# The last visit of the last token block in two halves of 256 tokens, with the expert steps spread over its half units

## The edit

The last visit (group 2 of the hidden tiles, token block 3) gets eight half units of 256 tokens in the place of four units: first its four hidden tiles on tokens 0 to 255, then on tokens 256 to 511, so there are 44 units and not 40. The steps of experts 0, 1 and 2 are put at the units listed in `EXPERT_AT`; those of block 2 now end within the loop. The first two tiles of block 3 are added, normalised and turned in the loop, the other two after it; the last store is one of two tiles no longer, but two of one tile. The core of the diff:

```diff
-UNITS1 = [(h, b, i) for h, tiles in enumerate(GROUPS1) for b in range(4) for i in tiles]
+UNITS1 = [(h, b, i, part) for h, tiles in enumerate(GROUPS1) for b in range(4)
+          for part in ((0, 1) if (h, b) == (2, 3) else (None,)) for i in tiles]
+EXPERT_AT = ((29, 30, 31, 32, 33), (33, 34, 35, 36, 37), (37, 39, 41, 42, 43))
...
+def unit_cols(q):
+    return {None: slice(0, D), 0: slice(0, D // 2), 1: slice(D // 2, D)}[unit_part(q)]
+def unit_tiles(q):
+    return {None: range(4), 0: (0, 1), 1: (2, 3)}[unit_part(q)]
...
-        for j in range(0, NT, 2):
+        for j in range(0, NT - 2, 2):
             sp.wait_ge(self.s_y, j + 2)
             sp.dma_start(self.out[j:j + 2].rearrange("a p n -> p a n"), self.X[:, j:j + 2, :]).then_inc(self.s_st, 16)
+        for j in (NT - 2, NT - 1):
+            sp.wait_ge(self.s_y, j + 1)
+            sp.dma_start(self.out[j], self.X[:, j, :]).then_inc(self.s_st, 16)
...
-            nc.scalar.activation(self.SG[:, u % 2, :], PB[0][:, :], ACT.Silu).then_inc(self.s_silu, 1)
+            nc.scalar.activation(self.SG[:, u % 2, c], PB[0][:, c], ACT.Silu).then_inc(self.s_silu, 1)
             for e in range(3):
-                if u == 29 + 4 * e:
+                if u == EXPERT_AT[e][0]:
                     for t in range(4):
                         norm(8 + e, t)
...
             split(QF1 + u, self.HF[:, u % 2, :], self.s_h, N0 + u + 1)
+            if u == 41:
+                norm(11, 0)
+                norm(11, 1)
+            if u == 42:
+                copy_turned(3, 0, 4)
+                copy_turned(3, 1, 5)
...
-        turned(2, 3, 2, slice(0, D))
-        for t in range(4):
-            norm(11, t)
-        for t in range(4):
-            copy_turned(3, t, 4 + t)
-        for pair in range(2):
-            keep(3, pair, 2 + pair)
-            weigh(slice(2 * pair, 2 * pair + 2), 4 + pair)
-        for pair in range(2):
-            turned(3, 4 + pair, 4 + pair, slice(2 * pair * P, (2 * pair + 2) * P))
+        keep(3, 0, 4)
+        norm(11, 2)
+        norm(11, 3)
+        weigh(slice(0, 2), 4)
+        copy_turned(3, 2, 6)
+        copy_turned(3, 3, 7)
+        turned(3, 4, 0, slice(0, 2 * P))
+        keep(3, 1, 6)
+        weigh(slice(2, 4), 5)
+        turned(3, 5, 1, slice(2 * P, 4 * P))
...
             if VISIT[QF1 + u - 1][3]:
-                add(QF1 + u - 1, range(4))
+                add(QF1 + u - 1, unit_tiles(QF1 + u - 1))
+            if u == 40:
+                stats(11, (0, 1))
+                moments(11, (0, 1), 0)
...
-        turned(2, 3, 2, slice(0, D))
-        for pair in range(2):
-            add(QF1 + N1 - 1, (2 * pair, 2 * pair + 1))
-            stats(11, (2 * pair, 2 * pair + 1))
-            moments(11, (2 * pair, 2 * pair + 1), pair)
-        for t in range(4):
-            result(2, t, (3, 2, 0, 1)[t])
-        for pair in range(2):
-            gates(3, (2 * pair, 2 * pair + 1), pair)
-        for pair in range(2):
-            turned(3, 4 + pair, 4 + pair, slice(2 * pair * P, (2 * pair + 2) * P))
-        for t in range(4):
-            result(3, t, (6, 7, 0, 1)[t])
+        add(QF1 + N1 - 1, (2, 3))
+        stats(11, (2, 3))
+        moments(11, (2, 3), 1)
+        gates(3, (0, 1), 0)
+        turned(3, 4, 0, slice(0, 2 * P))
+        result(3, 0, 2)
+        result(3, 1, 3)
+        gates(3, (2, 3), 1)
+        turned(3, 5, 1, slice(2 * P, 4 * P))
+        result(3, 2, 5)
+        result(3, 3, 7)
...
-                ins = three_pass(nc, PB[a][:, :], (self.GUH[i % 4][:, a, k, :], self.GUL[i % 4][:, a, k, :]),
-                                 (self.XTH[:, b, k, :], self.XTL[:, b, k, :]), k == 0, k == KT - 1)
+                ins = three_pass(nc, PB[a][:, c], (self.GUH[i % 4][:, a, k, :], self.GUL[i % 4][:, a, k, :]),
+                                 (self.XTH[:, b, k, c], self.XTL[:, b, k, c]), k == 0, k == KT - 1)
...
-            down(QF1 + u - 1)
+                if u == 42:
+                    pe.wait_ge(self.s_xa, 4 * 27 + a + 1)
+                    turn(11, a, 4 + a)
+            down(QF1 + u - 1, unit_tiles(QF1 + u - 1))
...
-        weighed(2, range(4), 3, 2)
-        down(QF1 + N1 - 1)
-        pe.wait_ge(self.s_htl, 3)
-        output(2, 0, 3)
-        output(2, 1, 2)
-        pe.wait_ge(self.s_silu, N0 + N1)
-        output(2, 2, 0)
-        pe.wait_ge(self.s_h, N0 + N1)
-        output(2, 3, 1)
-        for t in range(4):
+        pe.wait_ge(self.s_xhi, 4 * 11 + 2)
+        hidden(3, 0, 4)
+        hidden(3, 1, 4)
+        down(QF1 + N1 - 1, (2, 3))
+        for t in (2, 3):
             pe.wait_ge(self.s_xa, 4 * 27 + t + 1)
             turn(11, t, 4 + t)
-        pe.wait_ge(self.s_y, 12)
-        for t in range(4):
-            hidden(3, t, 2 + t // 2)
-        for pair in range(2):
-            pe.wait_ge(self.s_xhi, 4 * 11 + 4)
-            weighed(3, (2 * pair, 2 * pair + 1), 4 + pair, 4 + pair)
-        for pair in range(2):
-            pe.wait_ge(self.s_htl, 4 + pair)
-            for t in (2 * pair, 2 * pair + 1):
-                output(3, t, (6, 7, 0, 1)[t])
+        pe.wait_ge(self.s_silu, N0 + N1)
+        weighed(3, (0, 1), 4, 0)
+        pe.wait_ge(self.s_xhi, 4 * 11 + 4)
+        hidden(3, 2, 6)
+        hidden(3, 3, 6)
+        pe.wait_ge(self.s_htl, 4)
+        pe.wait_ge(self.s_y, 12)
+        output(3, 0, 2)
+        output(3, 1, 3)
+        pe.wait_ge(self.s_h, N0 + N1)
+        weighed(3, (2, 3), 5, 1)
+        pe.wait_ge(self.s_htl, 5)
+        output(3, 2, 5)
+        output(3, 3, 7)
```

More of the change, by code:

```diff
@@ L628, in visits @@
     v = 0
-    for base, groups in ((0, GROUPS0), (QT0, (tuple(range(G + 1)),)), (QF1, GROUPS1)):
+    for base, groups in ((0, GROUPS0), (QT0, (tuple(range(G + 1)),))):
         q = base
@@ L636, in visits, with unit_part @@
                 v += 1
-    return table
+    for u, (h, b, i, part) in enumerate(UNITS1):
+        table[QF1 + u] = (v + 4 * h + b, b, i == GROUPS1[h][0], i == GROUPS1[h][-1])
+    return table
+def unit_part(q):
+    return UNITS1[q - QF1][3] if q >= QF1 else None
+def unit_cols(q):
+    return {None: slice(0, D), 0: slice(0, D // 2), 1: slice(D // 2, D)}[unit_part(q)]
+def unit_tiles(q):
+    return {None: range(4), 0: (0, 1), 1: (2, 3)}[unit_part(q)]
 VISIT = visits()
@@ L698, in __init__ @@
         self.HL = at("HL", [P, 3, D], 162, F32R)
-        self.XT3 = [at(f"XT3_{e}", [P, 4, D], 8 * e) for e in range(4)]
+        self.XT3 = [at(f"XT3_{e}", [P, 4, D], (0, 8, 16, 8)[e]) for e in range(4)]
         self.HS = [at(f"HS{e}", [P, 4, E8 * R16 + E8], 32 + 8 * e) for e in range(4)]
@@ L791, in sync @@
             down(i, d["d1"], 21 + i)
-        for j in range(0, NT, 2):
+        for j in range(0, NT - 2, 2):
             sp.wait_ge(self.s_y, j + 2)
             sp.dma_start(self.out[j:j + 2].rearrange("a p n -> p a n"), self.X[:, j:j + 2, :]).then_inc(self.s_st, 16)
-        sp.wait_ge(self.s_st, 16 * NT // 2)
+        for j in (NT - 2, NT - 1):
+            sp.wait_ge(self.s_y, j + 1)
+            sp.dma_start(self.out[j], self.X[:, j, :]).then_inc(self.s_st, 16)
+        sp.wait_ge(self.s_st, 16 * (NT // 2 + 1))
     def gpsimd(self, pool, attention):
@@ L909, in split @@
                 act.wait_ge(self.s_dn, q - 2)
-            nc.scalar.copy(self.HH[:, q % 3, :], src).then_inc(self.s_hh, 1)
+            c = unit_cols(q)
+            nc.scalar.copy(self.HH[:, q % 3, c], src[:, c]).then_inc(self.s_hh, 1)
         def fuse(m):
@@ L1020, in scalar @@
         for u in range(N1):
+            c = unit_cols(QF1 + u)
             for e in range(3):
-                if u == 31 + 4 * e:
+                if u == EXPERT_AT[e][2]:
                     keep(e, 0, 2)
@@ L1028, in scalar @@
                 act.wait_ge(self.s_h, N0 + u - 1)
-            nc.scalar.activation(self.SG[:, u % 2, :], PB[0][:, :], ACT.Silu).then_inc(self.s_silu, 1)
+            nc.scalar.activation(self.SG[:, u % 2, c], PB[0][:, c], ACT.Silu).then_inc(self.s_silu, 1)
             for e in range(3):
-                if u == 29 + 4 * e:
+                if u == EXPERT_AT[e][0]:
                     for t in range(4):
                         norm(8 + e, t)
-                if u == 30 + 4 * e:
+                if u == EXPERT_AT[e][1]:
                     for t in range(4):
                         copy_turned(e, t, 2 + t % 2)
-                if u == 32 + 4 * e:
+                if u == EXPERT_AT[e][3]:
                     turned(e, e + 1, 2, slice(0, D))
             split(QF1 + u, self.HF[:, u % 2, :], self.s_h, N0 + u + 1)
+            if u == 41:
[4 more added lines that the diff above has]
+                copy_turned(3, 1, 5)
             for i, when in WEIGHT1_AT.items():
@@ L1102, in add @@
             for j in js:
-                if j < 3:
+                if unit_part(q) is not None and j % 2 == 0:
+                    dve.wait_ge(self.s_acc, 3 * v + j // 2 + 1)
+                elif unit_part(q) is None and j < 3:
                     dve.wait_ge(self.s_acc, 3 * v + j + 1)
```

(14 more changed lines are left out.)

## What the kernel has to compute

```python
# L1_attn on h = layernorm(x): a Taylor-like series plus a SwiGLU of 1248 hidden features
ffn_out = silu(h @ ffn_gate_w.T) * (h @ ffn_up_w.T) @ ffn_down_w.T
x = x + approx_out + ffn_out
# L1_ffn on the new x, no norm of its own: 8 experts of rank 16, top 2 of them
logits = flat @ router_w.T + router_b
topv, topi = top_k(softmax(logits), 2)
gates = topv / sum(topv)
h = einsum('nd,erd->ner', flat, A)
out = einsum('ner,eor->no', h * w[:, :, None], Bm) * SCALING
x = x + out
```

## Baseline

| what | before |
|---|---|
| median of three runs | 1395.42 us |
| the profiled execution, its own time | 1396.56 us |
| its span | 1394.8 us |
| TensorE busy | 1330.2 us (95%) |
| VectorE, ScalarE, GpSimd busy | 902.1 us (65%), 745.5 us (53%), 359.2 us (26%) |
| mean granted TensorE clock | 0.993 |
| granted clock in the last of 40 slices | 0.8 |
| chain that ended last: PE, DVE, ACT | 81%, 11%, 3% |

### One profiled run, no edit

One profiled execution on the slowest core, in us unless ns is written; L12 is line 12 of the kernel. 1 busy time (PEld: TensorE's weight loads), 2 busy tenths in 40 slices (PEclk: granted clock), 3 DMA queues, 4 the chain that ended last, 5 costly groups with the idle time before them and its releaser, 6 DMA issues.

```text
span 1394.8 us, 22295 instructions
## 1 busy us (share of the span) xinstructions
PE 1330.2 (95%) x8176; PEld 1105.2 (79%) x8176; DVE 902.1 (65%) x1641; ACT 745.5 (53%) x1512; POOL 359.2 (26%) x262
## 2 busy tenths in 40 slices
PE   4999999999999978999999999999999999999997
PEld 3788888888888856788788787787888888888885
DVE  6888887888888897766766877767523232223445
ACT  4776676777668687655656766642221121213332
POOL 4010100001010104666666776611120020110000
PEclk9999999999999999999999999999999999999998
DMA  3300000000000013100300310010010020000001
GB/s 143 106 1 2 1 0 0 0 0 0 0 0 0 1 48 109 44 1 5 117 0 23 108 46 1 16 46 23 23 46 1 1 68 0 23 1 0 31 31 61
DMA packets 15496, 39.24 MB, mean 28 GB/s; under 512 B 2241, under 2 KB 2625, under 8 KB 14913
## 3 DMA queue, kind: packets, MB, share of 16 engines
q1 hardware_dynamic: 15424, 38.30, 8.3%
HBM read 34.10 MB, written 4.19 MB: 27 GB/s over the span
## 4 chain that ended last, share of the span: by engine, by line
PE 81%; DVE 11%; ACT 3%; issue 2%; POOL 1%; DMA 0%; DVEq 0%; POOLq 0%; ACTq 0%
PE PB L63 17%; PE PB L65 17%; PE PB L64 17%; PE PB L1450 6%; PE PB L1452 6%; PE PB L550 5%; PE PB L513 3%; PE PB L565 2%; PE PB L538 2%; DVE tT L1091 1%; DVE X L1108 1%; PE PB L1322 1%; DVE taKTT L423 1%; DVE anmx L431 1%; PE PB L1411 1%
## 5 line engine op out<-in xcount | busy, mean ns | idle before, releaser
L1091 DVE SCALAR_TENSOR_TENSOR tT<-PB,tsgu,tT 128x512 f32<-128x512 f32 x224 | 157.7, 745 | 101.1 <-PE PB L1452 93.5
L814 POOL TENSOR_TENSOR tT<-tT 128x512 f32<-128x512 f32 x112 | 171.0, 1527 | 141.8 <-DVE tT L1091 141.8
L903 ACT ACTIVATE tT<-PB,tsgu 128x512 f32<-128x512 f32 x224 | 141.8, 685 | 114.6 <-PE PB L1452 108.0
L341 ACT ACTIVATE taPR<-PB,anmx 128x128 f32<-128x128 f32 (+1 forms) x512 | 174.0, 428 | 35.7 <-DVE anmx L431 33.3
L1450 PE MATMUL PB<-tXTH,tQ 128*128 128x512 f32 x448 | 177.5, 396 | 9.9 <-DVE tT L1091 7.6
L1452 PE MATMUL PB<-tXTL,tQ 128*128 128x512 f32 x448 | 174.9, 391 | 0.0
L280 POOL TENSOR_TENSOR taRA<-taRA,taRB 128x512 f32<-128x512 f32 x32 | 44.9, 1404 | 390.9 <-DVE taRB L406 390.9
L1286 DVE TENSOR_TENSOR tHF<-PB,tSG 128x512 f32<-128x512 f32 x40 | 27.7, 692 | 180.8 <-PE PB L65 180.8
L431 DVE TENSOR_REDUCE anmx<-PB 128x2 f32<-128x512 f32 (+1 forms) x192 | 128.3, 684 | 16.3 <-PE PB L533 9.0
L63 PE MATMUL PB<-tXTH,tGUH 128*128 128x512 f32 x320 | 125.4, 392 | 0.0
L65 PE MATMUL PB<-tXTH,tGUL 128*128 128x512 f32 x320 | 124.7, 390 | 0.0
(11 more groups left out here) (171 smaller groups left out, 3185.7 us busy)
## 6 DMA issues: line engine op xcount, KB each, us to landing
tRGI<-in_gu SPq DMA_DIRECT2D x14, 512.0 KB, 4.7
tRG<-in_gu SPq DMA_DIRECT2D x10, 512.0 KB, 3.5
X<-in_x SPq DMA_DIRECT2D x8, 512.0 KB, 3.4
out<-X SPq DMA_DIRECT2D x8, 512.0 KB, 2.8
tRDI<-in_d SPq DMA_DIRECT2D x14, 256.0 KB, 2.8
tSC<-in_sd SPq DMA_DIRECT2D x14, 256.0 KB, 4.0
X<-in_wqkvo SPq DMA_DIRECT2D x3, 1024.0 KB, 7.4
tRD<-in_d SPq DMA_DIRECT2D x10, 256.0 KB, 3.3
```

The lines of the kernel that those rows point to most:

```text
L341: ins = nc.scalar.activation(PR[:, j, h * w:(h + 1) * w], SC[j][:, h * w:(h + 1) * w], ACT.Exp, bias=nmx[:, j, h:h + 1])
L814: nc.gpsimd.tensor_tensor(t[:, 0, :], t[:, 0, :], t[:, 1, :], ALU.add).then_inc(self.s_sum, 1)
L903: nc.scalar.activation(self.T[:, m % 4, p, :], PB[k][:, :], ACT.Identity, scale=self.sgu[:, c:c + 1]).then_inc(self.s_ta, 1)
L1091: nc.vector.scalar_tensor_tensor(t, PB[k][:, :], self.sgu[:, c:c + 1], t, ALU.mult, ALU.add).then_inc(self.s_tv, 1)
```

## Expected

TensorE bounds the kernel up to the last down matmuls, then a chain on all engines. From 1367.21 us, 6.7 us of work and 3.4 of stalls give 1377.3; about 25 behind gives 1402, forecast 1401 us, range 1395.5 to 1405.

## Measured

The kernel now needs 0.78% more time.

The changed kernel took 1405.91 us (median of four runs, 1405.29 to 1406.87) beside 1395.19 us for the kernel before (now the median of four runs): a ratio of 1.0078, 95% interval 1.0063 to 1.0093. It is slower by 10.7 us.

What follows compares the result with a forecast made beforehand.

Steps and rivals of the forecast that it cites:

- The work moved into the loop: Before the last down matmuls end, TensorE gains 2.7 us of block 2 outputs, 0.9 turned tiles, 1.9 half router block.
- The half units: In the last visit, 192 matmuls of 256 columns cost about 1.2 us more than the 96 they replace.
- The waits: In the loop, 3.4 us of stalls: block 10 normalisations ahead of a split, block 2 gates and table loads before a Silu.
- The loop's end: Start of the tail at 1367.21 us moves to about 1373.9 by added TensorE work, then to 1377.3 with stalls.
- The part behind the loop: After the last down matmuls, two tiles in chained pairs take about 25 us instead of 27.6.
- the first pair's outputs and results: Behind the loop, after the second router pair and before the second gates: 2 us.
- the second pair's outputs: Behind the loop, after turning and before the last addition: 2.3 us.
- The store: Last step behind the loop, after the last addition: 3.2 us.
- the step from the sum to the time: Whole span: the sum of 1402 us taken as worst, about 1401 us as likeliest, since some stalls will overlap.
- the part taken off: Whole span: some stalls overlap, so likeliest about 1401 us instead of the sum of 1402.
- The rival: Half units hide all expert steps, tail at full clock takes some 20 us: 1394 us; within 0.2% 0.22, faster 0.10.

## Review

### Why the prediction was right in direction and too small

Main cause: until its last down matmul the kernel is bound by TensorE, and the change put work there that had run in TensorE's idle time behind the loop, and made the loop's units too short to hide the steps of the other engines where these were put. Behind the loop, the order in which the two pairs of tiles were taken kept the saving small, and so did a lower granted clock in the traced execution (0.64 against 0.79). From one common mark the last down matmul ended 10.8 us later than before (55.9 against 45.0 us), while the part behind it got only 1.2 us shorter (26.4 against 27.6 us). With the outputs of block 2 put back behind the loop, the waits in the loop moved away, and the two pairs of tiles behind it unchained, the time fell from 0.78% to 0.11% above the kernel before. The halving of the units by itself was not it: alone, it cost 0.15%.

- **The work moved into the loop: right.** The prediction counted 2.7 us for the four outputs of block 2; with them alone put back the loop ended 2.8 us earlier. It counted 0.9 us for two turned tiles and 1.9 us for half a router block; in the changed kernel's trace they take 0.7 and 1.85 us. No run put these back alone.
- **The half units: mechanism right, size too small.** 1.2 us were counted from starts 0.12 us apart, for 192 matmuls in the place of 96 at 0.23 us (by these rounded figures 1.0 us). With the half units alone the loop ended 2.1 us later, of which 0.4 us is a wait for a low half.
- **The waits: right.** The prediction named the four normalisations ahead of a split and the gates with two table loads ahead of a Silu, and counted 3.4 us of stalls. TensorE waited 1.0 and 1.4 us at these two places and 0.5 us at a third that was not named, for a normalised tile; with the three moved away the loop ended 3.6 us earlier. The loop's end was forecast at 1377.3 us and came at 1377.8, in part by luck: from the common mark TensorE had 8.0 us more work (6.7 counted) and 2.9 us of waits (3.4 counted).
- **The part behind the loop: right in kind, 1.4 us too short.** The prediction said that two tiles would need about 25 us because the pairs are in line; it was 26.4 us. Its listed terms add up to 25.3 us. The terms that were too small are the first pair's outputs and results (2 us forecast, 2.8 measured from 1390.63 to 1393.42 us) and the second pair's outputs (2.3 forecast, 3.0 measured from 1398.08 to 1401.04 us): ten of these twelve matmuls took about 0.43 us or more, and two 0.23 us, where the sum had more of them at 0.23. The store was counted too long, at 3.2 us as before, though the last one is now of one tile: 2.5 us from the last addition to the end. Unchaining the pairs alone took 4.0 us off the time; in its trace the order gave 2.6 us and the faster last outputs the rest.
- **Where it failed: the step from the sum to the time, and the size of the part behind the loop.** The prediction called its sum of 1402 us for the span the worst case and took 1 us off, since some stalls would overlap. No row stood behind that: the span came out at 1404.2 us, and moving the stalls away gave back 3.6 us, where 3.4 had been counted. It also set a sum of spans beside a measured time, although the span of the kernel before was 1394.8 us and its profiled run took 1396.56 us. Of the 4.9 us between the forecast of 1401 us and the measured 1405.91 us, 1.3 us are the part taken off (1402.3 to 1401), 0.5 us the loop's end, 1.4 us the part behind it, where the outputs at the lower clock were too cheap in the sum, and 1.7 us the time beyond the traced span (1405.91 less 1404.2). Adding the sum's growth of 7.5 us (1402.3 less 1394.8) to the median of 1395.4 us would have given about 1403 us, still 3 us too little.
- **The rival, that half units hide all expert steps and the part behind the loop runs at full clock (1394 us): neither half came true.** TensorE waited inside the loop, and behind it the granted clock was 0.64, against 0.79 before.

### What to carry to other kernels

Before moving steps forward out of a serial end, look at which engine is idle there and which is saturated where the steps will go: the idle time behind the loop was free for TensorE, the loop was not, and four outputs of 2.7 us moved into it cost 2.8 us. Cutting the last unit in two pays only if the rest gets shorter too; here the two halves of the end were put in line on three engines, and half the work took nearly the whole time. Shorter units also need shorter helpers: whatever stands in program order ahead of a Silu or a split has to fit in a unit.

### What the runs showed of the hardware

- The clock of TensorE behind the loop differs between executions of the same code. After a wait of 4.5 us in each, 16 router records took 3.63 us in the changed kernel, and the stretch ran at a granted clock of 0.64; in the kernel with only the loop's waits moved the records took 2.94 us, the clock was 0.79, and the stretch was 1.7 us shorter. The Trainium skill (TensorE: Matmul & The Clock Gate, Part 1) gives two levels, 1.2 and 2.4 GHz, set by how busy the engine has been; on the two levels the rows agree, with matmuls of 512 columns 0.43 or 0.23 us apart, a ratio of nearly two. Why two equal waits led to different clocks, no run here shows.
- Half the columns are not half the time on the other engines: 128x512 to 128x256 took VectorE's product from 0.69 to 0.42 us and ScalarE's Silu from 0.60 to 0.38 us.
- A change of ScalarE's table cost 1.28 us and no more: the Exp ended at 1359.22 us, the load ran from 1359.24 us, the Silu began at 1360.53 us. The Trainium skill (ScalarE: Activation LUTs, What ACT_TABLE_LOAD costs) has about 1283 ns for the load, which agrees, and about 1380 ns more for a drain; these rows have no such gap, and the measurement decides.
- The time outside the span grew: it was 1.74 to 1.87 us in the runs of the kernel before, 2.27 to 2.87 us in those of the changed kernel, and 2.12 to 3.50 us, mostly about 2.2, in the runs of the five experiments, which all have the half units. By the middle values (1.8 and 2.6 us) about 0.8 us of the loss lies there; what it is stays open.
